# A new order of the attention steps on every engine, with one set of moments for both norms

**Profiler page.** One profiled execution on the slowest core, in us unless ns is written; L12 is line 12 of the kernel. 1 busy time (PEld: TensorE's weight loads), 2 busy tenths in 40 slices (PEclk: granted clock), 3 DMA queues, 4 the chain that ended last, 5 costly groups with the idle time before them and its releaser, 6 DMA issues.

```text
span 500.6 us, 15834 instructions; the slowest of 8 cores (494.4 to 500.6 us)
## 1 busy us (share of the span) xinstructions
PE 459.3 (92%) x6459; PEld 322.1 (64%) x6459; DVE 372.9 (74%) x1385; ACT 311.8 (62%) x534; POOL 294.2 (59%) x435
## 2 busy tenths in 40 slices
PE   6698999999978998888988787999999999999986
PEld 4366677777646775543343455777777777777774
DVE  7878788888858884512643889788888888898751
ACT  1367777777756786162352055677777777778751
POOL 5568698666526442072093358677777777766430
PEclk9899999999999999997999899999999999999996
DMA  5416500000000000043061000000000000000000
GB/s 131 129 14 148 107 5 1 3 1 3 1 2 2 3 3 0 1 123 82 4 174 27 0 3 2 13 15 14 15 13 15 14 15 14 15 14 15 13 13 24
DMA packets 15323, 14.94 MB, mean 30 GB/s; under 512 B 10160, under 2 KB 14036, under 8 KB 14932
## 3 DMA queue, kind: packets, MB, share of 16 engines
q1 hardware_dynamic: 11884, 11.08, 8.7%
q0 software_dynamic: 1536, 2.50, 2.0%
q10 hardware_dynamic: 1832, 0.37, 0.4%
HBM read 6.38 MB, written 2.41 MB: 18 GB/s over the span
## 4 chain that ended last, share of the span: by engine, by line
PE 80%; DVE 13%; ACT 2%; issue 1%; DMA 1%; SPq 1%; POOL 0%; ACTq 0%; DVEq 0%; POOLq 0%
PE bank L550 15%; PE bank L560 11%; PE bank L412 9%; PE bank L497 7%; PE bank L507 7%; PE bank L484 5%; PE bank L472 4%; PE bank L526 4%; PE bank L455 4%; PE bank L1424 4%; PE bank L462 4%; PE bank L1329 1%; PE bank L1289 1%; DVE image L1298 1%; SPq L166 1%
## 5 line engine op out<-in xcount | busy, mean ns | idle before, releaser
L734 POOL TENSOR_TENSOR first_prob<-first_prob,first_row_max 128x512 f32<-128x512 f32 (+1 forms) x39 | 38.5, 991 | 38.4 <-DVE first_row_max L879 38.2
L727 POOL TENSOR_TENSOR last_rstd<-last_moments,minus_half 98x4 f32<-98x4 f32 x32 | 32.6, 1018 | 44.0 <-DVE last_moments L825 44.0
L734 POOL TENSOR_TENSOR last_prob<-last_prob,last_row_max 128x392 f32<-128x392 f32 x48 | 40.6, 849 | 20.7 <-DVE last_row_max L879 20.7
L727 POOL TENSOR_TENSOR first_rstd<-first_moments,minus_half 128x4 f32<-128x4 f32 (+1 forms) x26 | 25.6, 986 | 33.7 <-DVE first_moments L825 33.7
L550 PE MATMUL bank<-last_xn_t,last_w 128*128 128x392 f32 x96 | 44.2, 552 | 1.2 <-ACT last_xn_t L638 1.2
L1527 POOL DMA_DIRECT2D conv_down<-conv_front x48 | 23.7, 502 | 33.7 <-ACT conv_front L1479 33.7
L758 POOL TENSOR_SCALAR last_xn<-last_x_all,last_moments,last_rstd 98x96 f32<-98x96 f32 x56 | 39.3, 712 | 1.5
L550 PE MATMUL bank<-first_xn_t,first_w 128*128 128x512 f32 (+1 forms) x78 | 38.6, 586 | 1.3 <-ACT first_xn_t L638 1.3
L560 PE MATMUL bank<-last_w,last_hid_t 128*98 128x96 f32 x384 | 37.7, 256 | 0.0
L560 PEld LDWEIGHTS bank<-last_w,last_hid_t 128*98 128x98 f32 x384 | 35.5, 170 | 2.2 <-issue 0.7
L638 ACT ACTIVATE last_prob_t<-bank 128x392 f32<-128x392 f32 x48 | 23.1, 505 | 20.9 <-PE bank L497 20.9
(11 more groups left out here) (219 smaller groups left out, 1216.2 us busy)
## 6 DMA issues: line engine op xcount, KB each, us to landing
conv_down<-conv_front SPq DMA_DIRECT2D x48, 50.8 KB, 2.3
conv_down<-conv_front POOLq DMA_DIRECT2D x48, 50.8 KB, 2.1
conv_w_hyper<-L_Wh SPq DMA_DIRECT2D x2, 1188.0 KB, 11.3
y<-last_y SPq DMA_DIRECT2D x16, 147.0 KB
first_x_all<-x SPq DMA_DIRECT2D x1, 1392.0 KB, 7.6
first_x_all<-x SPq DMA_DIRECT2D x1, 768.0 KB, 6.3
first_w<-L_w ACTq DMA_DIRECT2D x2, 144.0 KB
last_w<-L_w SPq DMA_DIRECT2D x2, 144.0 KB
```

The costliest lines, as they stand in the source:

```text
L727: pool.tensor_tensor(rstd[:, 0:n], moments[:, 5, 0:n], minus_half[0:TOKENS, 0:n], ALU.pow).then_inc(rstd_done, 1)
L734: pool.tensor_tensor(logits, logits, row_max[:, s, 0:2 * n].unsqueeze(2).to_broadcast([P, 2 * n, N]), ALU.subtract).then_inc(sub_done, 1)
```

**Timings so far.**

| | before |
|---|---|
| median of 3 runs | 504.52 us |
| the profiled execution's own time | 502.71 us |
| its span on the slowest core | 500.6 us |
| TensorE busy (matmuls) | 459.3 us, 92% |
| VectorE busy | 372.9 us, 74% |
| ScalarE busy | 311.8 us, 62% |
| GpSimd busy | 294.2 us, 59% |
| share of the chain that ended last | TensorE 80%, VectorE 13%, ScalarE 2% |

**Computes.**

```python
xn = layer_norm(x)
q, k, v = split(xn @ qkv_w + qkv_b)          # 6 heads of 16
attn = softmax(q * 16**-0.5 @ k.T + bias + mask)
x1 = x + (attn @ v) @ proj_w + proj_b
h = gelu(layer_norm(x1) @ w1 + b1)           # 384 hidden channels
y = x1 + h @ w2 + b2
```

**Change tried.** Each engine's list of a step is put in another order. TensorE does the projection (now of quad k-1), the value and second MLP product, then the transposes of the probabilities, then weighing and scores in a row, then all transposes of quads together, the three hidden products, and key and query, which are now those of quad k+2. ScalarE copies the turned probabilities at the head of a step, and key and query copies stand at its end. Finished quads go back to the image one step sooner, and a block has one step less. The statistics of norm 1 of quad k+2 and norm 2 of quad k-1 lie in one buffer with a further axis, so that the sums, means and variances of both are taken by one set of instructions on VectorE, and the inverse roots of both by one on GpSimd. Some waits for banks and buffers move with the order. The projection keeps its bank. The diff is cut to its core: left out are buffers, semaphores and the changed index of the moments.

```diff
@@ -72,7 +72,7 @@
 
 def swin_steps(shape, step):
 
-    for k in range(-3, shape.quads + 3):
+    for k in range(-3, shape.quads + 2):
         step(k)
 
 
...
@@ -334,6 +334,17 @@
 
         return x_all[:, TILES * j:TILES * j + shape.tiles(j), :]
 
+    def norms_at(k):
+
+        return [(norm, j) for norm, j in ((0, k + 2), (1, k - 1)) if 0 <= j < QUADS]
+
+    def norms_in_one(k):
+
+        norms = norms_at(k)
+        if len(norms) == 2 and shape.tiles(k + 2) == shape.tiles(k - 1):
+            return [(slice(0, 2), shape.tiles(k - 1))]
+        return [(slice(norm, norm + 1), shape.tiles(j)) for norm, j in norms]
+
     def by_slot(ps, n):
         return ps[:, 0:n * KEYS].rearrange("p (t w n) -> p t w n", t=n, w=2)
 
...
@@ -423,6 +431,8 @@
             pe.wait_ge(x_cut, j + 1)
             if 0 < j < 4:
                 pe.wait_ge(x_copied, j)
+            elif j >= 4:
+                pe.wait_ge(att_t_copied, j - 2)
             for t in range(shape.tiles(j)):
                 last = pe.transpose(x_ps[0:TOKENS, t, :], x_t[j % 2][:, t, :, :].rearrange("c i n -> c (i n)"),
                                     ident[0:C, 0:C])
...
@@ -477,6 +487,8 @@
 
             pe.wait_ge(q_copied, j + 1)
             pe.wait_ge(k_copied, j + 1)
+            if j > 0:
+                pe.wait_ge(pt_copied, SLOTS * j)
             for t in range(shape.tiles(j)):
                 for img in range(2):
                     for s in range(SLOTS):
@@ -489,8 +501,8 @@
             pe.wait_ge(exp_done, SLOTS * j + s + 1)
             if s == 0 and j > 0:
                 pe.wait_ge(x1_done, j)
-            elif s == 1 and j < FINAL:
-                pe.wait_ge(k_copied, j + 2)
+            elif s == 1:
+                pe.wait_ge(k_copied, min(j + 2, QUADS))
             elif s == 2 and j > 2 and to_image:
                 pe.wait_ge(y_placed, j - 2)
             for t in range(shape.tiles(j)):
...
@@ -562,62 +576,53 @@
             last.then_inc(mlp_done, 1)
 
         def step(k):
-            placed, earlier, prev, here, after, further, ahead = (
-                0 <= k + n < QUADS for n in (-3, -2, -1, 0, 1, 2, 3))
+            earlier, prev, here, after, further, ahead = (0 <= k + n < QUADS for n in (-2, -1, 0, 1, 2, 3))
             if k < 0 and (k > -3 or not from_image):
                 keep_warm(2, banks[1])
-            if k == -1:
-                before.wait_for_all(pe)
-            if placed and to_image and k <= QUADS:
-                take_y(k - 3)
+            if k == -1 and from_image:
+
+                pe.matmul(o_bank[:, :], ones[:, 0:P], ones[:, :], start=True, stop=True)
+            if k == -1 and not from_image:
+                weights.order_rel(pe, banks[4])
+                weights.fold_beta2(pe, banks[6])
+            if prev:
+                project(k - 1)
+            if k == MASKS_AT + 1:
+                later.order_rel(pe, banks[6])
             if after:
-                key(k + 1)
                 value(k + 1)
             if earlier:
                 mlp_out(k - 2)
-            if placed and to_image and k > QUADS:
-                take_y(k - 3)
             if here:
-                attend(k, 0)
+                for s in range(SLOTS):
+                    attend(k, s)
+                for s in range(SLOTS):
+                    weigh(k, s)
             if after:
-                query(k + 1)
+                score(k + 1)
+            if prev:
+                xn2_transposed(k - 1)
+            if here:
+                att_transposed(k)
+            if further:
+                xn1_transposed(k + 2)
+            if prev:
+                for i in range(CHUNKS_OF_HIDDEN):
+                    hidden(k - 1, i)
+            if earlier and to_image:
+                take_y(k - 2)
+            if further:
+                if k == -2:
+                    before.wait_for_all(pe)
+                key(k + 2)
+                query(k + 2)
             if ahead and from_image:
                 take_x(k + 3)
             if k == -3:
                 before.finish_up(pe)
-            if here:
-                attend(k, 1)
-                attend(k, 2)
-                for s in range(SLOTS):
-                    weigh(k, s)
-            if prev:
-                xn2_transposed(k - 1)
-            if k == -1:
-                if from_image:
-
-                    pe.matmul(o_bank[:, :], ones[:, 0:P], ones[:, :], start=True, stop=True)
-                else:
-                    weights.order_rel(pe, banks[4])
-                    weights.fold_beta2(pe, banks[6])
-            if after:
-                score(k + 1)
-            if prev:
-                hidden(k - 1, 0)
-            if here:
-                att_transposed(k)
-            if prev:
-                hidden(k - 1, 1)
-            if further:
-                xn1_transposed(k + 2)
-            if prev:
-                hidden(k - 1, 2)
-            if here:
-                project(k)
-            if k == MASKS_AT:
-                later.order_rel(pe, banks[6])
             if k == QUADS:
                 later.fold_on_pe(pe, [banks[2], banks[3], banks[4]])
-            if k > QUADS and to_image:
+            if k >= QUADS and to_image:
                 keep_warm(2, banks[1])
 
         def keep_warm(n, free):
@@ -690,28 +695,24 @@
 
         def step(k):
             prev, here, after, further = (0 <= k + n < QUADS for n in (-1, 0, 1, 2))
-            if after:
-                query_copy(k + 1)
+            if here:
+                for s in range(SLOTS):
+                    prob_t_copy(k, s)
             if prev:
                 xn2_t_copy(k - 1)
-                gelu(k - 1, 0)
             if here:
                 att_t_copy(k)
-            if prev:
-                gelu(k - 1, 1)
             if further:
                 xn1_t_copy(k + 2)
             if prev:
-                gelu(k - 1, 2)
+                for i in range(CHUNKS_OF_HIDDEN):
+                    gelu(k - 1, i)
             if after:
-                exp(k + 1, 0)
+                for s in range(SLOTS):
+                    exp(k + 1, s)
             if further:
                 key_copy(k + 2)
-            if after:
-                exp(k + 1, 1)
-                exp(k + 1, 2)
-                for s in range(SLOTS):
-                    prob_t_copy(k + 1, s)
+                query_copy(k + 2)
 
         if not from_image:
             weights.load_qkv(act, weights.qkv_parts[1::2])
@@ -721,11 +722,12 @@
 
     @block.gpsimd
     def _(pool):
-        def inverse_root(rstd, moments, var_done, rstd_done, j):
-            n = shape.tiles(j)
-            pool.wait_ge(var_done, j + 1)
-            pool.tensor_tensor(rstd[:, 0:n], moments[:, 5, 0:n], minus_half[0:TOKENS, 0:n], ALU.pow
-                               ).then_inc(rstd_done, 1)
+        def inverse_roots(k):
+            pool.wait_ge(var_done, k + 3)
+            for norms, n in norms_in_one(k):
+                last = pool.tensor_tensor(rstd[:, norms, 0:n], moments[:, 5, norms, 0:n],
+                                          minus_half[0:TOKENS, norms, 0:n], ALU.pow)
+            last.then_inc(rstd_done, 1)
 
         def subtract_max(j, s):
             n = shape.tiles(j)
...
@@ -778,13 +783,9 @@
                 if k == 1:
                     pool.wait_ge(halo_done, 2 * IMAGES)
                 cut_x(k + 3)
-            if here:
+            if after:
                 for s in range(SLOTS):
-                    subtract_max(k, s)
-            if prev:
-                inverse_root(rstd2, moments2, var2_done, rstd2_done, k - 1)
-            if further:
-                normalise1(k + 2)
+                    subtract_max(k + 1, s)
             if k == 1:
                 later.clear(pool)
             if k == 0 and from_image:
@@ -803,49 +804,58 @@
 
     @block.vector
     def _(dve):
-        def layer_norm_stats(j, stats, moments, sign, stats_done, sums_done, mean_done, var_done):
-
-            n = shape.tiles(j)
-
-            def moment(i):
-                return moments[:, i, 0:n]
-
-            for t in range(n):
-                last = dve.bn_stats(stats[:, t, :], tokens_of(j)[:, t, :])
+        def norm_stats(k):
+
+            for norm, j in norms_at(k):
+                if norm == 1:
+                    add_attention(j)
+                    dve.wait_ge(x1_done, j + 1)
+                else:
+                    wait_for_x(j)
+                for t in range(shape.tiles(j)):
+                    last = dve.bn_stats(stats[:, norm, t, :], tokens_of(j)[:, t, :])
             last.then_inc(stats_done, 1)
-            dve.wait_ge(stats_done, j + 1)
-            dve.tensor_tensor(moment(0), stats[:, 0:n, 1], stats[:, 0:n, 4], ALU.subtract)
-            dve.tensor_tensor(moment(2), stats[:, 0:n, 1], stats[:, 0:n, 4], ALU.add)
-            dve.scalar_tensor_tensor(moment(1), stats[:, 0:n, 2], C * LN_EPS, stats[:, 0:n, 5], ALU.add,
-                                     ALU.add).then_inc(sums_done, 1)
```

(128 more changed lines are left out.)

**Predicted.** TensorE was taken to bound; fewer returns to the whole array save 3.9 + 2.4 = 6.3 us, up to double with ways into tile work, plus about 1 us, minus 1 to 2 for stalls: about 7 us won, 498 us, range 491 to 506.

**Effect.** Slower: a run takes 2.9% more time than it did.

The kernel with the change takes 519.4 us against 504.78 us for the one before, measured side by side: a ratio of 1.0291, 95% interval 1.0267 to 1.0314. It is 2.9% slower. The times are medians over all executions and the ratios are taken from the fast ones alone, since in some executions the cores of one die show a lower granted clock and take longer. The profiled execution took 519.71 us, 17.0 us more than the one of before (502.71 us). I compare those two.

The account below looks back on a forecast made before the run.

Parts of the forecast that it names:

- The price of changing between tiles and the whole array: TensorE, both blocks: each return from tile matmuls to whole-array work costs 0.13 to 0.20 us; fewer returns save 6.3 us.
- Adding up over 29 full steps: TensorE's savings: 13 first-block steps x 2 x 0.15 = 3.9 us, 16 last-block steps x 0.15 = 2.4 us.
- the end of the first block 1 us shorter: First block's end: taking finished quads one step earlier trims about 1 us, an estimate.
- ScalarE's turn should fit: First-block step: ScalarE's longer turn of 13.2 us fits within some 13.7 us for TensorE.
- The 1 to 2 us set aside for stalls: Whole program: stalls from ScalarE's longer turn give back 1 to 2 us of the gain.
- The copy of the second norm: ScalarE, first-block step: this copy of 0.45 us falls within ScalarE's wait.
- The shared moments: VectorE and GpSimd: less work on engines that do not bound, so counted as nothing.
- The way to slower: ScalarE's turn or VectorE's attention division does not fit; 29 steps lose 0.5 us net each: 519 us; slower 0.22.

**Why the prediction was wrong.**

It forecast 498 us and a gain; the kernel takes 519.4 us against 504.78, outside the range. The main cause is that the new order makes TensorE wait longer where the pipeline of quads fills and empties, and that behind such waits its clock is 1.2 instead of 2.4 GHz: the filling of the first block, its end and the filling of the last block are 3.1, 7.8 and 5.6 us longer, together 16.5, of 17.0 us between the profiled executions. Throw-away matmuls put into the gaps there to keep TensorE busy, with every wait kept, took the ratio to before from 1.0291 to 1.0174. They took 6.1 us off the end of the first block (24.8 to 18.7) and only 0.6 and 1.5 off the two fillings: in the end of the first block the clock is the larger part, in the fillings the waits are. Bringing the quads from the image ahead of the first norm's transposes in the last block's filling alone took that filling from 25.6 to 22.4 us.

- **The price of changing between tiles and the whole array** came out in size, in part by luck. It was forecast as 0.15 us for a return to the whole array, 0.30 a step in the first block. With the transposes of the finished quad put behind key and query, a step without a gap between its matmuls took 13.81 us against 14.14 before, 0.33 less. But only 0.20 of it lies at a return, in the hidden product that no longer follows the scores; at the transposes, from which the forecast also took its price, no gain is seen (2.03 us against 2.02, with a short wait for a norm among them), and 0.15 is a way into tile work, of the value matmuls, for which the sum had counted nothing. In the last block TensorE's own work is 12.44 - 0.37 = 12.07 us against 12.28, 0.21 less, where 0.15 was forecast. The Trainium skill, TensorEngine Tiling, Key Properties, says that changing the tiling mode drains the engine; by that rule the fewer changes save time, and the trace agrees with these numbers.
- **Adding up over 29 full steps** was the step that failed. The sum treated the program as steady steps only, with the end of the first block 1 us shorter. Measured, the 12 and 15 steps between the first and the last weighing of the two blocks changed by -2.5 and +1.9 us, the three stretches in which the pipeline is not full by +16.5. In those, little work of other quads lies between a product and its use: the second norm of quad 11 now starts with a projection at the head of the same step, and TensorE stood 1.87 us, 0.35 before; a quad from the image stood behind key and query, and the key of quad 1 waited 2.59 us, 1.36 before.
- **The clock** was not in the forecast. Before, TensorE was at 2.4 GHz through the end of the first block, with waits of up to 0.90 us in it. In the kernel after, behind waits of 1.87 and 0.57 us, the granted clock was 0.72 to 0.83, and hidden matmuls took 4.51 instead of 2.81 us. The Trainium skill, TensorE: Matmul & The Clock Gate, "What's actually happening", says that the gate sets the clock by how busy the engine has been recently; the throw-away matmuls agree, since with them the clock was 1.00 and the same matmuls took 2.84 us. The size of this loss differs between cores: in a kernel that changed nothing in this stretch it took 19.9 us on some cores and 24.9 on others. The slowest core sets the time, and without the throw-away matmuls every changed kernel had one at 24.7 us or more.
- **"ScalarE's turn should fit"** was right of the turn, and missed a wait. The step of the first block took 14.52 us, because the transposes of a finished quad stood ahead of key and query and write the bank that the second GELU reads; put behind them, ScalarE kept up in most full steps with 13.81 us, the steps of this block took 4.9 us less and the kernel took 512.28 us. The 1 to 2 us set aside for stalls were 0.7 us in each step. The copy of the second norm, put at 0.45 us, took 0.59.
- **The shared moments** were counted as nothing, since neither engine bounds. They were a gain: in the new order, each norm with its own moments made the kernel 525.31 us, and the last block's steps 7.3 us longer. There VectorE, with slack by its busy share, lay with TensorE in a ring of 12.91 us that set the step: the copy from the image waited for the end of TensorE's step, and TensorE's transposes for the attention that VectorE writes behind its statistics.
- **The way to slower** that was named gave 519 us, and that number came out, but not for its reason. It priced 29 steps at 0.5 us net each. A steady step lost 0.38 us in the first block and 0.10 to 0.17 in the last; the 26 steps between weighings without the one with the mask work lost 4.1 us (4.7 - 2.5 + 1.9, medians of the cores), and that one gave back 4.7.
- **The step with the mask work**, from 20.2 to 15.5 us on the median of the cores, was overlooked: before, VectorE's mask work stood ahead of the row maxima, and TensorE waited 2.82 us and fell to half clock. This reading is from the traces; no run moved the mask work alone.

With the throw-away matmuls, the finished quad behind key and query and the quads from the image early, all together, the kernel took 506.31 us, a ratio of 1.0049: 2.4 of the 2.9 points that the change lost. What of the first block's filling (3.1 us) is due to which move was not tried alone; with the throw-away matmuls it fell by 0.6 us only, and in the trace the value matmuls of quad 0 now stand behind a wait of 1.75 us for the bias table, and the key of quad 1 waits 4.06 us for the bias, 2.77 before. Sharing the moments in the old order was not tried either.

**What to carry to other kernels.**

Read a new order of a pipeline in three places: in the full step, and in the steps that fill and empty it, where nothing hides a wait; in blocks of 13 and 16 quads those steps lost 16.5 us where the 27 others together changed by 0.6. Ask of each wait there what the clock will be behind it, and give TensorE something to do in it if it can't be avoided. And before a transpose or copy is placed, ask which bank it writes and who reads that bank last: moving one group behind its neighbours took 4.9 us out of 12 steps, 1.0% of the time.

**What the runs showed of the hardware.**

The clock of TensorE fell to 1.2 GHz behind waits of 1.87 and 0.57 us with other work before and after them, and three stretches of 10 us in a row had 0.83, 0.72 and 0.76, so that waits of 2.4 us cost some 6 more: with the same waits and throw-away matmuls in the gaps the stretch was 6.1 us shorter, at a clock of 1.00. It is also a matter of luck: with the same program in that part, the end of the first block took 19.9 us on some cores and 24.9 on others in one execution. The inverse root as a power on GpSimd took 1.02 us for 4 columns and 1.67 for 8, so most of an instruction's time goes with its size here and sharing it saved 0.37 us, not half. Work behind a change between tiles and the whole array took longer in three forms: four transposes behind tile work 0.57 or 0.58 against 0.44 us, a hidden matmul behind the scores 1.06 against 0.86, and sixteen value matmuls, which use tiles, 0.81 behind whole-array work against 0.66 behind a projection in tiles. Not every change showed it: the scores took 1.04 us behind transposes and 1.05 behind the weighing.
